# Casting loads of 512 KB, eight in flight, in place of 1 MB, four in flight

**Profile.** One profiled execution on the slowest core, in us unless ns is written; L12 is line 12 of the kernel. 1 busy time (PEld: TensorE's weight loads), 2 busy tenths in 40 slices (PEclk: granted clock), 3 DMA queues, 4 the chain that ended last, 5 costly groups with the idle time before them and its releaser, 6 DMA issues.

```text
span 393.4 us, 6627 instructions
## 1 busy us (share of the span) xinstructions
PE 371.2 (94%) x2776; PEld 277.7 (71%) x2776; DVE 196.6 (50%) x630; ACT 50.5 (13%) x109; POOL 34.9 (9%) x72
## 2 busy tenths in 40 slices
PE   0597999999999999999999999999999999999994
PEld 0386677776686676778745665455888888888884
DVE  4704031220400404113094546936369999999975
ACT  3500101010010010101001310015101000001000
POOL 3122121222221222100000000000000000000000
PEclk9999999999999999999999999999999999999999
DMA  7999999999999999950000000002030000000001
GB/s 230 110 110 108 127 107 126 107 116 118 107 127 115 108 126 108 121 59 28 2 27 0 1 2 0 2 0 100 8 108 29 4 24 29 27 2 29 27 29 31
DMA packets 13424, 25.95 MB, mean 66 GB/s; under 512 B 1488, under 2 KB 2512, under 8 KB 13136
## 3 DMA queue, kind: packets, MB, share of 16 engines
q0 software_dynamic: 9216, 16.78, 42.5%
q1 hardware_dynamic: 2448, 6.29, 4.5%
q10 hardware_dynamic: 1728, 2.43, 1.9%
HBM read 71.63 MB, written 4.19 MB: 193 GB/s over the span
## 4 chain that ended last, share of the span: by engine, by line
PE 87%; DMA 10%; DVE 1%; issue 0%; SPq 0%; ACT 0%
PE ps L488 28%; PE ps L556 27%; PE ps L451 23%; DMA a<-in_adj_t 9%; PE ps L505 4%; PE ps L479 2%; PE ps L472 2%; DMA rows<-in_x 1%; PE ps L463 1%; PE ps L578 1%; DVE rows L846 0%; PE ps L436 0%; DVE rows L841 0%; SPq L253 0%; DVE rows L869 0%
## 5 line engine op out<-in xcount | busy, mean ns | idle before, releaser
L451 PE MATMUL ps<-xparts,a 128*128 128x256 f16 x1024 | 121.5, 276 | 5.5 <-DVE xparts L670 2.8
L451 PEld LDWEIGHTS ps<-xparts,a 128*128 128x128 fp8e4 x1024 | 100.7, 99 | 26.9 <-DMA a<-in_adj_t 3.5
L488 PE MATMUL ps<-a,gparts 128*128 128x512 fp8e4 x512 | 116.4, 379 | 0.0
L556 PE MATMUL ps<-stage,a 128*128 128x256 f16 x992 | 109.1, 273 | 0.3 <-DVE rows L846 0.3
L556 PEld LDWEIGHTS ps<-stage,a 128*128 128x128 fp8e4 x992 | 97.0, 98 | 12.1 <-DVE rows L846 0.6
L488 PEld LDWEIGHTS ps<-a,gparts 128*128 128x128 f16 x512 | 50.0, 98 | 56.4 <-issue 2.9
L677 DVE SCALAR_TENSOR_TENSOR rows<-rows,cols,ps 128x512 f32<-128x512 f32 x8 | 6.0, 748 | 92.2 <-PE ps L451 92.2
L846 DVE SCALAR_TENSOR_TENSOR rows<-ps,inv,rows 128x128 f32<-128x128 f32 x124 | 43.1, 348 | 7.7 <-PE ps L556 7.3
L303 POOL DMA_DIRECT2D a<-in_adj_t x64 | 34.1, 533 | 127.7 <-DMA a<-in_adj_t 122.6
L663 DVE TENSOR_TENSOR stage<-stage,a 128x2048 uint32<-128x2048 uint32 x14 | 31.9, 2278 | 0.2
L712 DVE SCALAR_TENSOR_TENSOR gparts<-ps,scale,gparts 128x512 f16<-128x512 f32 x8 | 6.0, 751 | 46.2 <-ACT gparts L332 46.2
(11 more groups left out here) (69 smaller groups left out, 191.9 us busy)
## 6 DMA issues: line engine op xcount, KB each, us to landing
a<-in_adj_t POOLq DMA_DIRECT2D x64, 256.0 KB, 10.0
rows<-in_x SPq DMA_DIRECT2D x4, 512.0 KB, 5.8
x_dram<-rows ACTq DMA_DIRECT2D x8, 256.0 KB, 7.4
xparts<-x_dram SPq DMA_DIRECT2D x2, 1024.0 KB, 5.0
out<-rows SPq DMA_DIRECT2D x7, 256.0 KB, 2.0
out<-rows SPq DMA_DIRECT2D x4, 64.0 KB, 2.1
w1t_sb<-in_w_t ACTq DMA_DIRECT2D x1, 128.0 KB, 6.8
turned<-in_wn ACTq DMA_DIRECT2D x1, 64.0 KB, 4.7
```

The lines of the kernel that those rows point to most:

```text
L451: mm = pe.matmul(sums1(s)[:, t, :], a8[:, s, j, t * P:(t + 1) * P], xparts[:, j, :], start=(j == 0 and t % 2 == 0), stop=(j == TILES - 1), ...
L488: mm = pe.matmul(ps[:, acc_bank(g), :], gparts[:, j, part * D:(part + 1) * D], a8[:, g, j, :], start=(first and j == jg * GT and part == 0 ...
L556: mm = pe.matmul(ps[:, P3_BANKS[t % 4], part * 2 * D:(part + 1) * 2 * D], a8[:, t // GT, j, (t % GT) * P:(t % GT + 1) * P], g1parts[:, j, ...
```

**Starting point.**

| | before |
|---|---|
| time, median of 3 | 395.22 us |
| the profiled execution's own time | 395.36 us |
| its span | 393.4 us |
| TensorE matmuls (PE) busy | 371.2 us, 94% |
| VectorE (DVE) busy | 196.6 us, 50% |
| GpSimd (POOL) busy | 34.9 us, 9% |
| granted TensorE clock | 0.998 of full |
| issue to landing of a chunk, median | 10.0 us |
| chain that ended last | PE 87%, DMA 10% |

**Computes.**

```python
def layer(h, w_self, w_neigh):
    return relu(h @ w_self.T + (A @ h) @ w_neigh.T)

x1  = layernorm(x + (x + A @ x))                 # pass 1
h   = layer(x1, w_self_0, w_neigh_0)             # pass 2
out = layernorm(x1 + layer(h, w_self_1, w_neigh_1))   # pass 3
```

**Patch.** The 64 casting transfers of 1 MB (at the source) become 128 of 512 KB, each with two of the four source tiles of a chunk. Eight are in flight in place of four, so that the bytes in flight stay 4 MB. There are eight semaphores in place of four. TensorE waits for a half before the matmuls that read it, and no longer for the whole chunk.

```diff
-FLIGHT = 4
+FLIGHT = 8
+HALF = GT // 2
+NHALF = 2 * NCHUNK
...
         def wait_all_landed(engine):
-            for n in range(NCHUNK - FLIGHT, NCHUNK):
+            for n in range(NHALF - FLIGHT, NHALF):
                 wait_landed(engine, n)
...
             pool.wait_ge(x_in[1], 16)
-            for n in range(NCHUNK):
-                g, c = divmod(n, CHUNKS)
+            for n in range(NHALF):
+                g, c = divmod(n, 2 * CHUNKS)
                 if n >= FLIGHT:
                     wait_landed(pool, n - FLIGHT)
-                pool.dma_start(a8[:, g, c * GT:(c + 1) * GT, :], adj_t[n].rearrange("p (t i) -> p t i", t=GT)
+                part = adj_t[n // 2][:, n % 2 * HALF * GW:(n % 2 + 1) * HALF * GW]
+                pool.dma_start(a8[:, g, c * HALF:(c + 1) * HALF, :], part.rearrange("p (t i) -> p t i", t=HALF)
                                ).then_inc(adj_in[n % FLIGHT], 16)
...
-                wait_landed(pe, s * CHUNKS + c)
                 for j in range(c * GT, (c + 1) * GT):
+                    if j % HALF == 0:
+                        wait_landed(pe, (s * TILES + j) // HALF)
                     for t in range(GT):
```

**Effect.** About level: a run takes 0.30% more time than it did.

| | before | after |
|---|---|---|
| time, median of 22 runs each | 395.22 us (394.69 to 396.69) | 396.38 us (395.76 to 397.14) |
| ratio | | 1.0030 (95% interval 1.0023 to 1.0036) |
| span of the profiled execution | 393.4 us | 395.2 us |
| the casting queue's packets, share of 16 engines | 9216, 42.5% | 18432, 45.8% |
| GpSimd busy | 34.9 us | 69.0 us |

The kernel became 1.16 us slower. The profiled execution of after took 397.10 us by itself, 0.7 us over its median, so its trace shows somewhat more than the typical loss.

What follows compares the result with a forecast made beforehand. The prediction took casting transfers to pace TensorE until chunk 12, then its own work. About 0.9 us gained by half-chunk waits was eaten by 1.0 us of packet cost, so it forecast 395.3 us, no change, range 394.0 to 397.4 us.

Steps and rivals of the forecast that it cites:

- forecast of no change: Whole kernel: 395.3 us, range 394.0 to 397.4 us; chances faster 0.16, same 0.54, slower 0.30.
- TensorE is held by the stream until chunk 12, and by its own work from there.: First adjacency sweep: TensorE's last wait for a chunk ends at 43.27 us; behind it over 0.9 us is in hand.
- Waiting by halves leaves half a chunk's matmuls behind the last landing and gives about 0.9 us.: At chunk 12, 0.87 us of matmuls in place of 1.75 us follow the last landing; at most about 0.9 us gained.
- Twice the packets cost about 0.08 us a chunk, 1.0 us up to chunk 12.: Casting queue: nine more packets per engine and chunk, at most 0.18 us, paid 13 times; about 0.08 us taken.
- At the worst the 20 ns per packet are paid in full, 396.7 us.: Strongest opposing case: casting stream loses 2.4 us before chunk 12 lands, 0.9 us comes back; slower had chance 0.30.
- A line through the packet times of two queues: Casting queue's 290 ns and q1's 116 ns packets, a third the source size, gave some 20 ns per packet, an upper estimate.
- More in flight brings nothing, since the bytes in flight stay the same.: Casting stream: four chunks stay in flight, and a chunk already lands every 2.64 us without a gap; no gain.

**Why the forecast of no change held, and which of its terms was wrong.**

The cause of the 1.16 us (396.38 against 395.22 us): the stream of casting transfers is slower in halves, and the last chunk for which TensorE waits, chunk 12, lands later by more than waiting for halves gives back. In the traces chunk 12 lands 2.07 us later after the first issue, and waiting by halves gives back 0.86 us. Most of the loss is made in the first chunks: with chunks 0 to 3 alone in halves, and TensorE waiting for whole chunks, the kernel took 396.39 us against 395.24 us, where all chunks in halves with that wait took 397.07 against 395.38 us.

The forecast of no change (395.3 us, 394.0 to 397.4) held because all its terms are small beside the kernel. That the time fell inside the range is partly luck: room for the loss was left by a price of packets that wasn't paid, and the loss came from the start, which the forecast didn't count.

- **"TensorE is held by the stream until chunk 12, and by its own work from there."** Right. In the changed kernel the last wait for a transfer is again for chunk 12 (45.72 us, before 43.27 us), though the stream stays 0.05 us a chunk slower to the end. That later slowness costs nothing.
- **"Waiting by halves leaves half a chunk's matmuls behind the last landing and gives about 0.9 us."** Right by the trace. From the first matmul after the landing to the product behind the chunk it is 0.89 us in place of 1.75 us. Taking the half-chunk wait away again made 397.07 us; against the kernel before that is 1.69 us, where the changed kernel has 1.16 us. By time it is thus 0.5 to 0.7 us, with intervals that overlap.
- **"Twice the packets cost about 0.08 us a chunk, 1.0 us up to chunk 12."** This is the term that failed, in size and in place. It took 0.08 us between nothing and 0.18 us without a row that chose it. The lasting cost is 0.05 us a chunk (2.593 against 2.541 us over the last 47 chunks), 13 x 0.05 = 0.7 us, and by one trace each only about half of it goes with the packets: 64 transfers of 1 MB in short packets took 2.570 us a chunk, 128 transfers with long packets 2.573 us.
- **What the sum left out** is the start. From 10 to 16 us the DMA engines wrote 90 GB/s in place of 107, about 1.0 us of the stream, and when chunk 4 had landed 1.27 us were lost. The traces of all kernels with 512 KB transfers at the start have this dip (88 to 95 GB/s), those with 1 MB transfers hardly (107, and 103 with short packets). The forecast took one rate for all chunks, from a stretch after the start. With 1.3 us up to chunk 4 and 0.05 us for each of the eight chunks behind it the sum is 1.3 + 0.4 - 0.9 = 0.8 us, beside the 1.16 us measured; the stream of the changed kernel lost 0.8 us from chunk 4 to chunk 12, and the half of it that the lasting cost doesn't explain is not placed. The forecast had 1.0 - 0.9.
- **"At the worst the 20 ns per packet are paid in full, 396.7 us."** The time came near it, for another reason: the full price would be 0.18 us a chunk (13 times that is 2.3 us, not 2.4), and short packets alone cost 0.03 once the stream runs steadily. A line through the packet times of two queues with different work gave a bound and no more: the engines' packets overlap (their mean busy share reads 1.06 before and 1.12 with short packets), and most of the longer busy time didn't slow the stream (115 and 114 GB/s).
- **"More in flight brings nothing, since the bytes in flight stay the same."** Right as put, but it must not be read as slack. With four halves in flight, 2 MB at the source, the kernel took 417.39 us.

The Trainium skill, "DMA: Bandwidth & Descriptors", under "Why small descriptors are slow (HBM only)", gives a fixed overhead of about 3 cycles per packet on the DMA engine's internal bus. At the 850 MHz that the same page uses for the fabric, eight more packets per engine and chunk would be 8 x 3.5 = 28 ns, by an estimate from that page. The run with short packets alone is of that size, 2.570 against 2.541 us, but twice the transfers with long packets took 2.573 us, so this is no proof of it. The same page has a rule under "Measured (HBM→SBUF, 128 partitions, SWDGE, issued from GpSimd)", to batch transfers to 1 MiB or more for at least 75% of the peak. Read as a loss for every smaller transfer, it isn't borne out by these traces for a deep queue: with 4 MB in flight the 512 KB transfers kept 2.541 / 2.593 = 98% of the rate.

Not settled: why the start is slower. Twice the transfers with long packets had lost 0.79 us when chunk 4 had landed, short packets in the old number of transfers 0.50 us, and the kernels with both 1.25 to 1.47 us, so at that point both have a share. With only four halves in flight the dip is there too (93 GB/s from 10 to 16 us), so eight issues in a row are not what makes it. At the end the two don't add up: together they cost 1.69 us, short packets alone 0.67 us, many transfers alone nothing measurable, since that run made most of its 0.79 us good by chunk 12 (0.26 us); how, is not shown. An unbroken source for each half, with waits for whole chunks, gave 396.19 us against 395.24 us, where reading 4 KB of every 8 KB gave 397.07 against 395.38 us; with intervals that overlap this neither proves nor excludes a share of the layout. All readings by landings and bytes rest on one trace of each kernel, and three of these (of the changed kernel, of the one with only chunks 0 to 3 in halves, and of the one with the unbroken source) are of executions 0.6 or 0.7 us over their kernel's median.

**What to carry to other kernels.**

Splitting a transfer pays once, by the work that no longer stands behind the last landing that anybody waits for (here 0.86 us by the trace), and costs on every transfer ahead of that landing; so find that landing first and count what lies ahead of it. Measure the start of a stream as a stretch of its own: its rate is not the steady rate, and here 1.27 of the 2.07 us were lost by the time chunk 4 had landed. Count queue depth in bytes: with transfers of half the size and still four in flight the kernel took 22 us more.

**What the runs showed of the hardware that was not expected.**

- Transfers of 512 KB on the casting queue, with 4 MB in flight, lose most at its start: 88 to 95 GB/s written from 10 to 16 us against 107 for 1 MB transfers, but 113 to 115 against 115 GB/s from 56 to 80 us. Short packets and the number of transfers each delay the landing of chunk 4 by themselves (0.50 and 0.79 us, one trace each).
- 2 MB in flight are not enough for this stream: 91 GB/s written from 56 to 80 us, landings in bursts, 417.39 us. 4 MB hold 113 to 115 GB/s in 64 or 128 transfers.
- The mean busy share of the DMA engines rose from 1.06 to 1.12 with packets of half the size, while the bytes moved fell only from 115 to 114 GB/s. So here a higher share did not mean a slower stream in the same measure.
